# A mixture-of-experts stage: dense products over all experts replaced by tiles of routed rows

**Trace summary.** The page is one execution under the profiler, slowest core; times in us unless marked ns, Lnnn a source line. Parts: engine busy times, 40 slices in busy tenths (PEclk is TensorE's granted clock), DMA queues, the critical chain, the costliest instruction groups (busy, mean ns, idle before and its releaser), DMA issues. The chain is left out here.

```text
span 1308.1 us, 24673 instructions
## 1 busy us (share of the span) xinstructions
PE 1220.0 (93%) x7168; PEld 1055.2 (81%) x7168; DVE 954.8 (73%) x2018; ACT 701.2 (54%) x1860; POOL 642.5 (49%) x664
## 2 busy tenths in 40 slices
PE   6888879999999999999999999999995999999995
PEld 5767767888888878888878888888884788888885
DVE  3857647767777767677767677677773699999997
ACT  3003236666656756666656666666661555555552
POOL 0600045555666655565746665565542344555452
PEclk9868979999999999999999999999996899999998
DMA  9300011020010121111121020011012011111100
GB/s 280 101 1 1 1 49 23 20 65 26 18 55 20 26 60 26 25 50 25 21 65 25 18 58 18 25 25 25 17 26 81 27 49 48 48 48 48 38 10 33
DMA packets 37039, 53.23 MB, mean 41 GB/s; under 512 B 12368, under 2 KB 21392, under 8 KB 35888
## 3 DMA queue, kind: packets, MB, share of 16 engines
q1 hardware_dynamic: 36912, 51.75, 14.5%
HBM read 50.55 MB, written 1.18 MB: 40 GB/s over the span
## 5 line engine op out<-in xcount | busy, mean ns | idle before, releaser
L936 ACT ACTIVATE a_probs<-ps,a_nbias 128x128 f32<-128x128 f32 (+7 forms) x256 | 192.7, 753 | 156.2 <-DVE a_nbias L1052 155.5
L1064 DVE TENSOR_TENSOR a_pT_l<-ps,a_pT_h 128x512 fp32r<-128x512 f32 x288 | 185.0, 684 | 92.4 <-ACT a_pT_h L946 92.3
L1052 DVE CUSTOM_DVE_ANT_0 ps<-ps,a_mask,a_nqrs 128x128 f32<-128x128 f32 (+7 forms) x256 | 206.6, 821 | 62.6 <-issue 38.4
L805 POOL TENSOR_TENSOR a_qsum<-a_qrot 128x512 f32<-128x512 f32 x64 | 82.3, 1285 | 233.0 <-DVE a_qrot L699 233.0
L946 ACT ACTIVATE a_pT_h<-ps 128x512 fp32r<-128x512 f32 x288 | 159.7, 619 | 11.2 <-PE ps L1214 10.4
L1214 PE MATMUL ps<-ident,a_probs 128*128 128x128 f32 x1152 | 154.9, 274 | 4.8 <-DVE a_pT_l L1064 3.8
L1392 POOL TENSOR_TENSOR m_act_l<-m_act_f,m_act_h 128x512 fp32r<-128x512 f32 x64 | 82.7, 1293 | 150.1 <-ACT m_act_h L1450 150.1
L50 PE MATMUL ps<-a_kT_h,a_qT_h 128*128 128x512 f32 (+3 forms) x384 | 133.5, 348 | 13.0 <-DVE a_qT_l L1039 3.9
L1214 PEld LDWEIGHTS ps<-ident,a_probs 128*128 128x128 f32 x1152 | 130.3, 140 | 18.0 <-DVE a_pT_l L1064 8.0
L51 PE MATMUL ps<-a_kT_l,a_qT_h 128*128 128x512 f32 (+3 forms) x384 | 134.3, 350 | 0.0
L52 PE MATMUL ps<-a_kT_h,a_qT_l 128*128 128x512 f32 (+3 forms) x384 | 133.9, 349 | 0.0
(11 more groups left out here) (206 smaller groups left out, 3231.7 us busy)
## 6 DMA issues: line engine op xcount, KB each, us to landing
a_recip<-recip_rows SPq DMA_DIRECT2D x64, 256.0 KB, 3.6
m_raw<-in_m_w SPq DMA_DIRECT2D x32, 385.0 KB, 3.0
a_wset<-in_a_wset SPq DMA_DIRECT2D x8, 1024.0 KB, 6.0
r_xT<-in_xT SPq DMA_DIRECT2D x1, 1024.0 KB, 5.7
x_tok<-in_x SPq DMA_DIRECT2D x1, 1024.0 KB, 9.4
f_quant<-in_f_up_q SPq DMA_DIRECT2D x1, 1024.0 KB, 11.8
f_scale<-in_f_up_scale SPq DMA_DIRECT2D x2, 512.0 KB, 11.7
f_quant<-in_f_down_q SPq DMA_DIRECT2D x1, 1024.0 KB, 14.3
```

The source lines that it names most:

```text
L936: act.activation(probs[:, s % 2, h, 0:L], score_bank(s, h), ACT.Exp, scale=-1.0, bias=nbias[:, s % 2, h:h + 1], accum_out=total[:, s % 2, ...
L1052: dve.tensor_tensor_reduce(out=score_bank(s, hh), in0=score_bank(s, hh), in1=mask[:, S - L:S], scale=nqrs[:, s % 2, hh:hh + 1], scalar=-MA ...
L1064: dve.tensor_tensor(pT_l[:, u % FBUF, :], turn_bank(("p", s, kt)), pT_h[:, u % FBUF, :].bitcast(F32), ALU.subtract).then_inc(pT_lo, 1)
```

**Starting point.**

| | before |
|---|---|
| median of 3 runs | 1308.95 us (1308.48 to 1312.35) |
| the profiled execution | 1309.91 us, its span 1308.1 us |
| mean granted clock of TensorE | 0.957 |
| busy over the span: TensorE, VectorE | 93%, 73% |
| busy over the span: ScalarE, GpSimd | 54%, 49% |
| HBM read, written | 50.55 MB, 1.18 MB |

**Computes.**

```python
logits = x @ gate_w.T + gate_b                      # x: 1024 x 256, 32 experts
topk_logits, topk_idx = top_k(logits, 4)
topk_weight = softmax(topk_logits)
xt = rows of x, repeated 4 times, sorted by expert
gate = min(xt @ w_gate[e] + b_gate[e], 7)           # 256 -> 128
up   = clip(xt @ w_up[e] + b_up[e], -7, 7)
outs = ((up + 1) * gate * sigmoid(1.702 * gate)) @ w_down[e] + b_down[e]   # 128 -> 256
y = sum over a token's four experts of outs * topk_weight
x = layernorm(x + y)
```

**Patch.** The attention stage no longer normalises its result; the expert stage does. While attention runs, ScalarE's queue fills a scratch tensor in HBM with empty rows (32 regions of 1,024 rows of 289 values) and clears four sums. Once the weights are known, a product with a triangular matrix gives each token its place within its expert's region, and GpSimd stores each token's row (256 values, 32 weights, its number) to its four places by 32 indirect DMAs. Then 63 tiles of 128 rows are worked through in plain fp32: the first tile of each expert, and up to 31 further ones whose expert and row are read from a table made on the chip. Each tile loads its rows and its expert's weights, and its result is added to one of four sums in HBM by an indirect accumulating DMA. The down projection runs one tile behind gate and up. At the end the four sums are read back and added.

```diff
+REGION = S
+DUMMY = NE * REGION
+OVER = NE - 1
+TILES = NE + OVER
+XW = D + NE + 1
+WW = 3 * D + 2 + NE
+YBUF = 4
...
+    def prepare(self, act, d):
+
+        rows = self.x.rearrange("(n p) c -> p n c", p=P)
+        act.dma_start(rows, d["c_empty_row"].rearrange("p (o c) -> p o c", o=1).broadcast_to([P, DUMMY // P + 1, XW]))\
+           .then_inc(self.filled, 16)
+        for y in self.y:
+            zero = d["c_empty_row"][:, 0:D].rearrange("p (o c) -> p o c", o=1).broadcast_to([P, NT, D])
+            act.dma_start(y[0:S, :].rearrange("(t p) c -> p t c", p=P), zero).then_inc(self.filled, 16)
...
+            def load_weights(i):
+                if i >= NW:
+                    sp.wait_ge(down_mm, i - NW + 1)
+                if i < NE:
+                    sp.dma_start(w[:, i % NW, :], d["m_w"][i]).then_inc(w_loaded[i % NW], 16)
+                else:
+                    e = sp.value_load(where[i - NE:i - NE + 1, 1:2], min_val=0, max_val=NE - 1)
+                    sp.dma_start(w[:, i % NW, :], d["m_w"][bass.ds(e, 1)].rearrange("o p c -> (o p) c"))\
+                      .then_inc(w_loaded[i % NW], 16)
+
+            def load_rows(i):
+                if i >= NX:
+                    j = i - NX
+                    sp.wait_ge(added[ybuf(j)], 16 * turn[j] + 16)
+                if i < NE:
+                    rows = scratch.x[i * REGION:i * REGION + P, :]
+                else:
+                    r = sp.value_load(where[i - NE:i - NE + 1, 0:1], min_val=0, max_val=DUMMY)
+                    rows = scratch.x[bass.ds(r, P), :]
+                sp.dma_start(xs[:, i % NX, :], rows).then_inc(xs_loaded[i % NX], 16)
...
+            for t in range(NT):
+                pool.wait_ge(coef_done, t + 1)
+                for k in range(TOPK):
+                    pool.indirect_dma_start(scratch.x, bass.IndirectOffsetOnAxis(slot[:, t, k:k + 1], 0), xa[:, t, :], None)\
+                        .then_inc(spread, 16)
+            for i in range(TILES):
+                b = ybuf(i)
+                pool.wait_ge(y_done, i + 1)
+                if turn[i] >= 1:
+                    pool.wait_ge(added[b], 16 * turn[i])
+                pool.indirect_dma_start(scratch.y[b], bass.IndirectOffsetOnAxis(
+                    xs[:, i % NX, D + NE:XW].bitcast(mybir.dt.uint32), 0), yb[:, b, :], None, compute_op=ALU.add)\
+                    .then_inc(added[b], 16)
...
+            def weighted(i):
+                b = ybuf(i)
+                act.wait_ge(down_mm, i + 1)
+                act.wait_ge(weight_done, i + 1)
+                if turn[i] >= 1:
+                    act.wait_ge(added[b], 16 * turn[i])
+                act.activation(yb[:, b, :], y_bank(i), ACT.Copy, scale=weight[:, i % 4:i % 4 + 1]).then_inc(y_done, 1)
...
+            for i in range(TILES):
+                j, v = i % 2, i % NW
+                dve.wait_ge(gu_mm, i + 1)
...
+                dve.tensor_scalar(gate[:, j, :], gu_bank(i)[:, 0:P], w[:, v, 3 * D:3 * D + 1], LIMIT, ALU.add, ALU.min)\
+                   .then_inc(gate_done, 1)
...
+                dve.tensor_tensor(act_f[:, i % 4, :], up1[:, j, :], glu[:, j, :], ALU.mult).then_inc(act_done, 1)
...
+                for a in range(2):
+                    for k in range(KD):
+                        last = pe.matmul(gu_bank(i)[:, a * P:(a + 1) * P],
+                                         w[:, i % NW, a * D + k * NI:a * D + (k + 1) * NI], xsT[:, i % 2, k, :],
+                                         start=(k == 0), stop=(k == KD - 1))
+                last.then_inc(gu_mm, 1)
...
+            def down(i):
+                pe.wait_ge(act_done, i + 1)
+                if i >= 2:
+                    pe.wait_ge(y_done, i - 1)
+                pe.matmul(y_bank(i), act_f[:, i % 4, :], w[:, i % NW, 2 * D:3 * D], start=True, stop=True)\
+                  .then_inc(down_mm, 1)
+
+            transpose_rows(0)
+            for i in range(TILES + 1):
+                if i + 1 < TILES:
+                    transpose_rows(i + 1)
+                if i < TILES:
+                    gate_up(i)
+                if i >= 1:
+                    down(i - 1)
```

More of the change, by code:

```diff
@@ L748, in slot @@
                     spread_recip(g, s - 1)
+            for semaphore in spent:
+                sp.sem_clear(semaphore)
             sp.dma_start(mask[:], d["c_mask"]).then_inc(mask_loaded, 16)
@@ L1306, in _, with __init__, moe_stage @@
                 slot(NKV - 1, s, last=True)
-            pe.wait_ge(y_done, NKV * STEPS)
-            norm.tensor(pe)
-def moe_stage(nc, ps, x_tok, xT_h, xT_l, ident, d, out):
+class ExpertRows:
+    def __init__(self, nc, ctx):
+        self.x = nc.dram_tensor("expert_rows", (DUMMY + P, XW), F32).ap()
+        self.y = [nc.dram_tensor(f"expert_sums{b}", (S + P, D), F32).ap() for b in range(YBUF)]
+        self.filled = ctx.enter_context(nc.semaphore("e_filled"))
+    def prepare(self, act, d):
[5 more added lines that the diff above has]
+            act.dma_start(y[0:S, :].rearrange("(t p) c -> p t c", p=P), zero).then_inc(self.filled, 16)
+def moe_stage(nc, ps, x_tok, ident, norm_in, scratch, d, out):
     with ExitStack() as ctx:
@@ L1315, in moe_stage @@
         sem = lambda n: ctx.enter_context(nc.semaphore(f"m_{n}"))
+        NX, NW = 10, 12
         gate_w = sb("gate_w", [P, KD, NE])
         gate_b = sb("gate_b", [P, NE])
+        before, ones = sb("before", [P, 2, P]), sb("ones", [P, NE])
+        before_r, every_r = sb("before_r", [P, P], F32R), sb("every_r", [P, P], F32R)
+        table = sb("table", [P, NE + 10])
+        xa = sb("xa", [P, NT, XW])
         xT = sb("xT", [P, KD, S])
@@ L1339, in moe_stage @@
-        x_joined, logit_mm, logit_done, absent_set, best_done, slots_set = (sem(n) for n in (
-            "x_joined", "logit_mm", "logit_done", "absent_set", "best_done", "slots_set"))
+        key, kept = sb("key", [P, NT, NE]), sb("kept", [P, NT, 8])
+        slot = sb("slot", [P, NT, TOPK], mybir.dt.uint32)
+        steps, over, cum, below = sb("steps", [P, NE, 7]), sb("over", [P, NE]), sb("cum", [P, NE]), sb("below", [P, NE])
+        junk = sb("junk", [P, NE])
+        owner, passed, row0, row1 = sb("owner", [P, 1]), sb("passed", [P, 1]), sb("row0", [P, 1]), sb("row1", [P, 1])
@@ new lines, in moe_stage @@
+        where = sb("where", [P, 2], I32)
+        xs = sb("xs", [P, NX, XW])
+        w = sb("w", [P, NW, WW])
+        xsT = sb("xsT", [P, 2, KD, P])
+        gate, glu = sb("gate", [P, 2, P]), sb("glu", [P, 2, P])
+        up, up1 = sb("up", [P, 2, P]), sb("up1", [P, 2, P])
+        act_f = sb("act_f", [P, 4, P])
+        weight, unused = sb("weight", [P, 4]), sb("unused", [P, 4, NE])
+        yb = sb("yb", [P, YBUF, D])
+        ysum = sb("ysum", [P, YBUF, NT, D])
+        gate_loaded, route_loaded, down_loaded = sem("gate_loaded"), sem("route_loaded"), sem("down_loaded")
@@ L1341, in moe_stage @@
+        r_ready, ids_set, none_set = sem("r_ready"), sem("ids_set"), sem("none_set")
+        x_tr, xT_done, logit_mm, logit_done, absent_set, best_done, slots_set = (sem(n) for n in (
+            "x_tr", "xT_done", "logit_mm", "logit_done", "absent_set", "best_done", "slots_set"))
         marked_done, nbest_done, exp_done, sel_done, masked_done, esum_done, rsum_done, coef_done = (sem(n) for n in (
             "marked_done", "nbest_done", "exp_done", "sel_done", "masked_done", "esum_done", "rsum_done", "coef_done"))
+        rank_mm, key_done, kept_done, slot_done = sem("rank_mm"), sem("key_done"), sem("kept_done"), sem("slot_done")
@@ L1343, in moe_stage @@
+        chain, where_done = sem("chain"), sem("where_done")
         coefT_mm, coefT_done, bias_mm, bias_done = (sem(n) for n in ("coefT_mm", "coefT_done", "bias_mm", "bias_done"))
[L1344 to L1348, removed]
@@ L1349, in moe_stage @@
-        norm = Norm(nc, ctx, "mn", x_tok, None, None, ident, (None, None))
-        TPH = HALF // P
-        PER = EPB * NHALF
-        LATER = 2
+        spread = sem("spread")
+        xs_loaded, w_loaded = [sem(f"xs_loaded{j}") for j in range(NX)], [sem(f"w_loaded{j}") for j in range(NW)]
+        xs_tr, xsT_done, gu_mm, gate_done, up_done, up1_done, glu_done, weight_done, act_done = (sem(n) for n in (
+            "xs_tr", "xsT_done", "gu_mm", "gate_done", "up_done", "up1_done", "glu_done", "weight_done", "act_done"))
@@ new lines, in moe_stage, with ybuf @@
+        down_mm, y_done = sem("down_mm"), sem("y_done")
+        added = [sem(f"added{b}") for b in range(YBUF)]
+        early_loaded = [sem(f"early_loaded{b}") for b in range(2)]
+        late_loaded = [sem(f"late_loaded{q}") for q in range(NT // 2)]
+        sum_done, stored = sem("sum_done"), sem("stored")
+        norm = Norm(nc, ctx, "mn", x_tok, None, None, ident, (None, None))
+        LAST4 = TILES - 12
+        def ybuf(i):
+            return i % YBUF if i < LAST4 else 2 + i % 2
+        turn, count = [], [0] * YBUF
@@ L1356, in moe_stage, with x_bank, xs_bank, gu_bank @@
+        for i in range(TILES):
```

(306 more changed lines are left out.)

110 lines of the change are left out of this document (32 added, 78 removed).

**After the run.** New time over old: 1.0965, so slower.

The changed kernel takes 1434.84 us (1432.03 to 1441.27, 4 runs) against 1308.72 us: a ratio of 1.0965, 95% interval 1.0923 to 1.1008. It is 126 us slower, and lies 145 us above the end of the forecast's range.

The account below looks back on a forecast made before the run. The prediction took TensorE as the last stage's limit, busy all 256 us from 1034 to 1290 us. It summed 1018 + 42 + 8 + 151 + 24 = 1243, about 1240 us, range 1180 to 1290.

Parts of the forecast that it names:

- the fill as hidden: In attention: the added 38 MB fill costs nothing, since most slices there move only 20 to 65 GB/s.
- The other side: Slower case, chance 0.14: indirect stores cost 3 us each, fill holds ScalarE's queue in attention 20 us; ends near 1355 us.
- the forecast's 1240 us: Whole kernel: predicted time about 1240 us, between 1180 and 1290; chance of faster 0.83.
- The last stage: Expert stage from routing weights, ready at 1018 us, to the end: 42 + 8 + 151 + 24 us.
- the 32 indirect stores: Between routing weights and first tile, GpSimd's stores take an estimated 1.3 us each, 42 us for 32.
- landing and first rows: Between the indirect stores and the tiles: first rows landing, 8 us.
- 63 tiles 156.6 for 151: Expert tiles of 128 rows: 2.4 us a tile with TensorE and DMA overlapping, 151 us in all.
- the end 22.2 for 24: After the tiles: 16 us from the last weighted sums, plus 8 for reading back four sums.
- The limit of a tile: In each expert tile: DMA 2.5 us for 0.69 MB at 280 GB/s, TensorE 2.3 us, both overlapping.

**Why the prediction was wrong.**

The main cause of the slower time is that ScalarE stands still for 199 us before attention. Its queue issues the 38 MB fill of the scratch rows in 0.7 us, and then four clearings of 1 MB, of which the first is held for 185.9 us, nearly until the fill has been moved. All that ScalarE does for attention comes behind these issues in its program. The kernel before with only this fill and its clearings added took 1504.4 us, 193.7 us more; with half of the fill 1409.5 us, 98.8 us more. With the changed kernel's clearings put ahead of the fill, the hold was 14 us and the kernel took 1296.1 us.

The steps of the forecast, one by one:

- **The forecast took the fill as hidden, at no cost, because most slices of attention move only 20 to 65 GB/s.** This is the step that failed. It looked at whether the engines that move data have room, and not at the queue that issues: free bandwidth says nothing of what an issue costs the engine that makes it. The fill's own issue took 0.7 us; the issues behind it paid 198 us. A small sign stood in the trace of the kernel before: SyncE issues 31 loads at its start without a wait between them; the first twelve take 0.4 to 0.5 us each, and then, with earlier ones still under way, a load of 1 MB takes 2.70 us to issue and one of 64 KB 3.78 us.

```profile
6.30 0.43 SPq L290 DMA_DIRECT2D x_tok<-in_x  x1
6.78 2.70 SPq L206 DMA_DIRECT2D f_quant<-in_f_up_q  x1
...
13.52 6.34 SPq L211 DMA_DIRECT2D f_scale<-in_f_down_scale  x2
19.90 3.78 SPq L213 DMA_DIRECT2D f_lora_a<-in_f_down_a  x1
```

- **The other side was named but sized wrong.** The forecast's way to a slower kernel had the fill hold up ScalarE's queue, for 20 us, and put most of its loss on dear indirect stores of 3 us. The hold alone was 199 us; the indirect stores took 1.3 us each where the rows are spread, and the accumulating ones 1.9 us (1.55 busy, 0.30 to the next).
- **The traffic was also not free.** When the hold was taken away by order alone, attention ran beside the fill and took 869.9 instead of 826.7 us; by the trace, because small transfers that each of its steps needs landed in 10.7 us instead of 1.5 and 3.7. So the forecast's 1240 us wasn't reached by repairing the hold: that kernel took 1296.1 us, with the fill still sharing the DMA engines.
- **The last stage was right.** From the point where the routing weights are ready to the end the forecast had 225 us (42 + 8 + 151 + 24); the trace has 223.6 (1215.8 to 1439.4). Term by term: the 32 indirect stores 39.6 for 42; landing and first rows 5.2 for 8; 63 tiles 156.6 for 151; the end 22.2 for 24. That the sum is so close is in part luck: the errors have both signs, and the 1.3 us for an indirect store were picked between bounds of 0.40 and 3.0 us. The stage, from the norm ahead of it, fell from 315.1 to 245.9 us.
- **The limit of a tile was right in part.** The forecast put DMA (2.5 us a tile at 280 GB/s) just above TensorE (2.3 us). For the first 120 us of tiles the DMA share is 1.01 to 1.09 at 281 to 298 GB/s, and accumulating stores start every 2.2 us (1267.7 to 1380.8 us, 52 of them). What it didn't have is, first, SyncE: in the second half of the tiles it reads the expert and the row from the table and issues its two loads in 2.2 us a tile, from 1321.4 to 1342 us without a wait. Whether SyncE or the DMA engines set the pace there, no run separates. Second, the last eleven stores start 3.3 us apart, because with two sums each waits until the one before last has landed. That was offset by the faster tiles ahead.

So the gain of 69 us was there as forecast, and was overpaid by 199 us in another stage, by one call added to ScalarE's program there. The Trainium skill, in "DMA: Bandwidth & Descriptors", section "Issuing engines are not separate DMA queues", says that the time a sequencer needs to initiate a DMA is usually small compared with the DMA itself. The first issue here agrees with it (0.7 us for 195 us of transfer); the one behind it doesn't (185.9 us for 1 MB), and the measurement decides. The Trainium skill, on the same page, "DMA: Bandwidth & Descriptors", section "Rules for kernel authors", advises to issue a transfer early, compute, and wait for it late; the changed kernel does that, and here it paid only once the transfer was the last issue on the queue of an engine that has work to do.

**What to carry to other kernels.**

Before a large background transfer is taken as hidden, look at the queue that issues it: what comes behind it, other issues first, then the engine's own work. Issue the small ones first and the large one last; here that order alone was worth 139 us. Then look at the small transfers that the stage beside it waits for, since even a stage that leaves the DMA engines mostly idle can have a chain of them: here attention took 43 us longer beside the fill. And a forecast for a rebuilt stage should also list what the rebuild does in other stages, and price each of those from an engine's program and not from an average.

**What the runs showed of the hardware.**

- A 38 MB transfer of 1156-byte rows from HBM to HBM was issued in 0.7 us when nothing was ahead of it on its queue, and in 3.1 us behind four transfers of 1 MB. A transfer of 1 MB issued behind it on the same queue kept the issuing engine for 185.9 and 186.9 us; behind half of it for 88.4 us.
- Another engine's queue was not held: while ScalarE was, two loads of 0.5 and 1 MB issued from SyncE at 170 us took 0.3 and 1.2 us to issue and landed in 10.9 and 14.0 us.
- Beside the fill, at about 200 GB/s, a 2 KB store landed in 10.7 us instead of 1.5, and a 256 KB load in 10.7 instead of 3.7.
